# Decoder slots stage: the output bias is added to x on GpSimd, ahead of the output addition, instead of in the slot values' bias

## The edit

`b_vo` no longer holds the output bias `b_o`. Instead GpSimd makes `x_bias` = x + `b_o` for the pair k-4, 128x512, as the last operation of its step, once the output addition of the pair before has read the single `x_bias` tile. VectorE's output addition waits for it and reads `x_bias` in place of `x_sb`.

```diff
             def slot_values_made():
                 dve.wait_ge(w.filled, 5)
                 nc.vector.tensor_copy(w.w_vo[:].rearrange("p c n -> p (c n)"), k_bank[:, 0:C * D]).then_inc(w.made, 1)
-                nc.vector.tensor_tensor(w.b_vo[:], q_bank[:, 0:D], w.b_o[:], ALU.add).then_inc(w.made, 1)
+                nc.vector.tensor_copy(w.b_vo[:], q_bank[:, 0:D]).then_inc(w.made, 1)
...
+    x_bias = sb("f_x_bias", [128, 2, D])
...
-    out_filled, y_ready = s("out_filled"), s("y_ready")
+    out_filled, xb_ready, y_ready = s("out_filled"), s("xb_ready"), s("y_ready")
...
             def output(at):
                 dve.wait_ge(out_filled, at.count(1, 1))
+                dve.wait_ge(xb_ready, at.count(1, 1))
                 wait(dve, stored[at.par], at.turn(16, 0))
-                nc.vector.tensor_tensor(y[at.par][:], out_bank[:].rearrange("p (t d) -> p t d", t=2),
-                                        x_sb[:, bass.ds(at.row, 2), :],
+                nc.vector.tensor_tensor(y[at.par][:], out_bank[:].rearrange("p (t d) -> p t d", t=2), x_bias[:],
                                         ALU.add).then_inc(y_ready, 1)
...
+            def bias_x(at):
+                wait(pool, y_ready, at.count(1, 0))
+                nc.gpsimd.tensor_tensor(x_bias[:], x_sb[:, bass.ds(at.row, 2), :],
+                                        w.b_o[:].unsqueeze(1).to_broadcast([128, 2, D]), ALU.add).then_inc(xb_ready, 1)
+
             def step(at):
                 if at.back(3).real:
                     reset_gate(at.back(3))
                 if at.real and not at.last:
                     one_over_deviation(At(at.i, at.off + 1, at.by))
                 if at.back(3).real:
                     old_less_candidate(at.back(3))
+                if at.back(4).real:
+                    bias_x(at.back(4))
```

## The computation

```python
def _forward(x, slot_init, slot_scale, w1, b1, w2, b2, gru_wih, gru_whh, gru_bih, gru_bhh, wv, bv, wo, bo, tau):
    S = jnp.broadcast_to((slot_init * slot_scale)[None], (Bn, Sn, D))
    ...
    h = jax.nn.gelu(ctx @ w1.T + b1, approximate=False)
    route_logits = (h @ w2.T + b2) / (jnp.abs(tau) + 0.1)
    topk_vals, topk_idx = jax.lax.top_k(route_logits, TOP_K)
    topk_w = jax.nn.softmax(topk_vals, axis=-1)
    alpha = jnp.sum(topk_w[..., None] * jax.nn.one_hot(topk_idx, Sn, dtype=x.dtype), axis=-2)
    slot_input = jnp.einsum('bts,btd->bsd', alpha, x)
    ...                       # GRU step: r, z, n from the mean inputs and the old slots
    h_new = (1.0 - z) * n + z * hs
    slot_values = S_new @ wv.T + bv
    out = jnp.einsum('bts,bsd->btd', alpha, slot_values)
    return out @ wo.T + bo

x = x + _forward(_layernorm(x), ...)
```

## Baseline

| | |
|---|---|
| time, median of 3 runs (lowest to highest) | 1489.91 us (1489.43 to 1490.02) |
| profiled execution: its time, its span | 1489.91 us, 1488.2 us |
| busy in the whole span: PE, DVE, ACT, POOL | 1413.3, 1092.2, 896.7, 821.2 us |
| slots stage, 1244 to 1450 us (206 us): PE, DVE, ACT, POOL | 199.63, 184.84, 155.84, 78.92 us |
| granted TensorE clock in that stretch | 1.00 |
| output addition `y` on VectorE, 128x512 | 32 times, median 681 ns |

### One profiled run, no edit

How to read it: one execution, slowest core, us unless ns; L and a number is a source line. 1 busy time by engine, 2 the same in 40 slices (tenths; PEclk the granted TensorE clock), 3 DMA queues, 4 the chain that set the end, 5 groups by cost and what they waited for, 6 DMA issues and landing times. The chain is left out here.

```text
span 1488.2 us, 57170 instructions
## 1 busy us (share of the span) xinstructions
PE 1413.3 (95%) x22238; PEld 1066.9 (72%) x22238; DVE 1092.2 (73%) x3057; ACT 896.7 (60%) x1541; POOL 821.2 (55%) x1152
## 2 busy tenths in 40 slices
PE   6999999999999999996999999999999949999998
PEld 4777777777777777765777777777777736666665
DVE  6777777777777777762677777777778648988985
ACT  3555555555555555553676767676666537777774
POOL 3455544555445554443477777777877634333342
PEclk9999999999999999997999999999999969999998
DMA  5500000000000000002100000000000000001011
GB/s 168 151 2 1 0 0 0 0 0 0 0 0 0 0 0 0 1 2 73 53 23 15 15 20 14 21 14 21 14 21 8 2 1 22 32 32 35 28 35 43
DMA packets 31207, 32.40 MB, mean 22 GB/s; under 512 B 3937, under 2 KB 29602, under 8 KB 31138
## 3 DMA queue, kind: packets, MB, share of 16 engines
q1 hardware_dynamic: 31138, 31.46, 6.9%
HBM read 23.06 MB, written 8.39 MB: 21 GB/s over the span
## 5 line engine op out<-in xcount | busy, mean ns | idle before, releaser
L1060 POOL TENSOR_SCALAR_AFFINE_SELECT a_probs_t<-a_probs_t 128x512 f32<-128x512 f32 x256 | 161.9, 666 | 63.1 <-ACT a_probs_t L709 63.1
L1595 DVE TENSOR_REDUCE c_neg_max<-score_banks 128x8 f32<-128x512 f32 (+1 forms) x128 | 116.6, 952 | 82.7 <-PE score_banks L1328 82.7
L1736 POOL TENSOR_SCALAR_AFFINE_SELECT c_probs_t<-c_probs_t 128x512 f32<-128x512 f32 x256 | 153.2, 634 | 14.7 <-ACT c_probs_t L1522 14.3
L1074 POOL TENSOR_TENSOR a_less<-a_attn,a_remote 128x512 f32<-128x512 f32 x32 | 40.8, 1274 | 218.2 <-DVE a_attn L884 218.2
L709 ACT ACTIVATE a_probs_t<-score_banks 128x2048 f32<-128x2048 f32 x64 | 120.2, 1877 | 47.7 <-PE score_banks L554 47.7
L1522 ACT ACTIVATE c_probs_t<-score_banks 128x2048 f32<-128x2048 f32 x64 | 120.2, 1878 | 26.4 <-PE score_banks L1356 26.4
L397 PE MATMUL side_banks<-a_xn_t,a_w_qk 128*128 128x256 f32 x512 | 133.2, 395 | 1.6 <-ACT a_xn_t L654 0.7
L861 DVE TENSOR_REDUCE a_neg_max<-score_banks 128x8 f32<-128x512 f32 (+1 forms) x128 | 116.4, 951 | 5.9 <-PE score_banks L524 5.9
L2161 POOL TENSOR_TENSOR r_hn<-rz_t,half_hn 128x256 f32<-128x256 f32 x32 | 23.3, 729 | 150.9 <-ACT rz_t L1990 150.9
L397 PEld LDWEIGHTS side_banks<-a_xn_t,a_w_qk 128*128 128x128 f32 x512 | 92.3, 195 | 12.7 <-issue 2.3
L664 ACT ACTIVATE a_k_z<-side_banks,a_b_k,row_half 128x256 f32<-128x256 f32 x128 | 61.7, 562 | 53.6 <-PE side_banks L397 53.6
(11 more groups left out here) (264 smaller groups left out, 3908.7 us busy)
## 6 DMA issues: line engine op xcount, KB each, us to landing
x_sb<-in_x SPq DMA_DIRECT2D x32, 256.0 KB, 2.9
ctx_in<-in_ctx SPq DMA_DIRECT2D x32, 256.0 KB, 2.7
out<-y SPq DMA_DIRECT2D x32, 256.0 KB, 2.1
w_ih<-in_ffn_w_ih SPq DMA_DIRECT2D x1, 768.0 KB, 4.9
w_hh<-in_ffn_w_hh SPq DMA_DIRECT2D x1, 768.0 KB, 6.1
a_raw_qk<-in_attn_qk_w SPq DMA_DIRECT2D x1, 512.0 KB, 3.8
a_raw_cross<-in_xattn_qk_w SPq DMA_DIRECT2D x1, 512.0 KB, 5.0
b_ih<-in_ffn_b_ih SPq DMA_DIRECT2D x1, 384.0 KB, 6.8
```

The source lines that it names most:

```text
L1060: nc.gpsimd.affine_select(out=probs, in_=probs, pattern=[[0, 4], [1, 128]], compare_op=ALU.is_ge, fill=0.0, base=-1, channel_multiplier=-1 ...
L1595: ins = nc.vector.tensor_reduce(neg_max[:, tt, :].rearrange("p (i s l) -> p i s l", i=4, s=2)[:, :, :, late], all_scores[:, :, :, 128 * (1 ...
L1736: nc.gpsimd.affine_select(out=heads, in_=heads, pattern=[[0, 4], [1, 128]], compare_op=ALU.is_ge, fill=0.0, base=0, channel_multiplier=-1) ...
```

## On the chip

Run time went up by 0.77%.

The changed kernel took 1501.16 us (median of 4 runs, 1499.71 to 1501.81) against 1489.67 us (1488.94 to 1490.02) of the kernel before: ratio 1.0077, 95% interval 1.0059 to 1.0094, so slower by 11.5 us. The profiled execution took 1500.57 us with a span of 1498.8 us, 10.6 us over the span before.

What follows compares the result with a forecast made beforehand. The prediction took the loop through VectorE (n_in to rz), ScalarE's tanh and GpSimd's r_hn and r_hn_c as the bound. Its terms: 1489.9 + 12.2 (f_xn) + 0.5 (z_hn) = 1502.6; forecast 1502.5 us, range 1494 to 1508.

Steps and rivals of the forecast that it cites:

- The bound of the stage: Slots stage: a loop of VectorE (n_in to rz), tanh, r_hn, r_hn_c closes the 8.03 us step; VectorE delays there lengthen it.
- Free dependences: Output addition: its new wait lies behind rz, in the loop's shadow, so no dependence is late for the change.
- free time on GpSimd: GpSimd idles 4.78 us after h_n, which gives room for the added 128x512 addition of 1.27 us.
- The collision: The new GpSimd addition, about 1377.2 to 1378.5, holds back f_xn, as two cross-stage tensor_scalar took 1.91 us instead of 0.72.
- The term for f_xn: Steps where f_xn meets the addition: its first half ends 0.45 us later, 27 times, 12.2 us.
- the time of the addition: GpSimd after h_n's end at 1377.12: the addition was to run from about 1377.2 to 1378.5.
- The term for z_hn in the last steps: Last steps, where z_hn follows h_n directly and may collide too: an estimate of 0.5 us.
- The other side: A single addition does not hold f_xn, or slack before n_in and on TensorE absorbs it: 1490.0 us; within 0.2%: 0.12.

## Review

### Why the prediction was right

**What made the kernel slower.** GpSimd's 128x512 addition held back VectorE instructions that run at the same time, and VectorE's row of instructions from n_in to rz is on the loop that sets the step. In the steady steps f_xn, a tensor_scalar from SBUF to SBUF, took 1.05 us for its pair instead of 0.72, and 26 steps grew by 0.31 us each (8.1 us); in the last steps one f_xn pair and then four z_hn, which have two SBUF inputs, were held longer, for 0.8 and 2.2 us. 8.1 + 0.8 + 2.2 is 11.1; less 0.4 us by which the stage's first rz came earlier it is, but for rounding, the 10.6 us of the spans; the medians differ by 11.5 us. With the addition made and read by nobody the kernel took 1499.98 us; with the same full addition started later in the step, so that it runs beside the VectorE instructions rz and y, which read PSUM, it took 1488.36 us, beside 1488.21 us for the kernel before on that chip.

**The bound of the stage held.** The prediction took the loop VectorE (n_in to rz), ScalarE's tanh, GpSimd's r_hn and r_hn_c, n_in as what sets the step, though TensorE is busy 97% of the stage before (199.63 of 206 us). After the change n_in still waited 0.52 us for r_hn_c, VectorE's part had grown from 5.03 to 5.33 us, and TensorE's wait for alpha at the slot inputs grew from 0.21 to 0.52 us in the step shown, so TensorE did not absorb the loss.

**Free dependences, and free time on GpSimd, held.** The prediction said that the output's new wait and operand cost nothing, since they stand behind rz, and that GpSimd's idle 4.78 us a step hold the addition. With all waits kept and the addition shrunk to 128x2 the kernel took 1488.15 us, beside 1488.21 us; and with the output's wait and operand taken out but the full addition kept it took 1499.98 us.

**The collision held, and was read from another stage.** In the kernel before, two such tensor_scalar of the cross stage took 1.91 us beside two GpSimd additions and ended 0.14 us behind the second. In the changed kernel the first f_xn ran from 1382.66 for 0.724 us, so to 1383.38, and the addition ended at 1381.95 + 1.28 = 1383.23: 0.15 us, the same distance. The Trainium skill's page "SBUF — State Buffer", section "SBUF: two separate sides", says that a port pair is shared by VectorE and GpSimd as an exclusive lock for a whole instruction, needed by a VectorE operation in a two-port mode, or by one with two SBUF inputs against a GpSimd operation that reads SBUF. The trace agrees in that f_xn and z_hn, both started behind the addition, end 0.15 and 0.28 us behind its end; z_hn is of the second kind, and that f_xn runs in a two-port mode no run here shows.

**Two terms were mis-sized, in opposite directions.** The term for f_xn was 27 meetings at 0.45 us, 12.2 us in all; it measured 26 steps at 0.31 us (8.1 us) and 0.8 us for the last one, together 8.8 us. The step that failed is the time of the addition: it was placed 0.1 us behind h_n's end, and its record begins 0.05 us before that end, so it ends 1.96 us behind h_n's start. On the clock of a step of the kernel before, where h_n starts at 1376.39, that is 1376.39 + 1.96 = 1378.35, and f_xn's first half would end at 1378.50 against 1378.18: 0.32 us. The overlap is short, so an error of 0.15 us in where one operation stands moved the cost by 0.13 of 0.45 us. The term for z_hn in the last steps was an estimate of 0.5 us, with no row behind it, and measured 2.2 us: z_hn is held until the addition is over, 1.33 to 1.49 us instead of 0.41, four times in a row. One term was 3.3 us too high and the other 1.7 us too low. That the forecast of 1502.5 us (its terms add up to 1502.6) came within 1.3 us of 1501.16 is therefore in part luck: the mechanism was right, and its two sizes were wrong in opposite directions.

**The other side.** The prediction named as the strongest way to no change that one addition does not hold f_xn back, or that slack absorbs it. Neither came about: each f_xn pair beside the full addition took 1.04 us or more instead of 0.72, and 0.31 us of that reached the step. Half the addition (0.73 us), which ends 0.03 us behind f_xn's start, left f_xn at 0.72 us and the 26 steady steps at 209.87 us, as before; the kernel took 1490.37 us, beside 1488.21 us.

### What to carry to other kernels

Idle time of GpSimd was not free here for an operation on SBUF: look at which VectorE instructions run in that gap. Those held here were SBUF-to-SBUF tensor_scalar and a scalar_tensor_tensor with two SBUF inputs; those that read PSUM were not. That the PSUM operand is what spares them was not tested by itself. The cross stage of this kernel showed the collision already (xn_b, shortest 405 ns, median 640 ns), and how long behind GpSimd's end the held instruction ends; the size in the changed stage hung on where the addition begins, to a tenth of a microsecond. If an operation collides on the loop that sets the step, try to start it on a semaphore of VectorE's that comes just ahead of PSUM work: here that left 0.15 us, within the noise, of a cost of 11.5 us.

### What the runs showed of the hardware that was not expected

- A scalar_tensor_tensor with two SBUF inputs is held as fully as the tensor_scalar. z_hn started at 1473.51, 0.08 us behind the addition's start, and ended at 1475.00, 0.28 us behind its end at 1474.72; f_xn's first half ends 0.15 us behind. Beside a 0.73 us addition z_hn took 0.94 us.
- Instructions that were not held beside the same addition: MATCH_REPLACE8 (0.20 us), the PSUM read slot_val (0.41 us) and, with the addition moved later in the step, the PSUM reads rz and y (0.68 us). Each has the length that it has beside an idle GpSimd.
- The kernel before pays for a collision too. In its steady steps neg_top, a tensor_scalar of 128x2, runs beside GpSimd's h_n and takes 328 ns (median), ending 0.02 us behind it; in the five steps in which it does not run beside h_n it takes 0.17 us. Whether those 0.16 us a step can be had back was not tried.

The tile neg_top in the kernel before, lengths in ns:

```profile
L2056 DVE TENSOR_SCALAR neg_top<-top x32: 169/328/332, 1215.7 to 1463.6; 128x2 f32<-128x2 f32 x32
```
